# Graph attention with the running maximum found in two stages, and x loaded on one queue

## The edit

The first 24 of chunk 0's 32 steps use `early_top`, the maximum over the first three chunks of x, and sum into the second half of PSUM. The product of x's last chunk with W is made behind that maximum. The whole maximum is found while chunk 0 runs; steps 24 to 31 use it, with rows r loaded back from DRAM. ScalarE then saves the early sums scaled by `share`, scales 24 tiles of y by `drop`, and VectorE adds the early sums to the late ones. The weights, then five pieces of x, each laid out by itself, then the identity are loaded by SyncE's queue; before, ScalarE's queue loaded the weights with the identity in them.

```diff
-WARMING = 7
+WARM = 2 * P
+WARMING, WARMING_ON = 13, 2
+EARLY = STEPS - TILES
+PEAK_AT, TOP_AT, CUT_AT, TURNED_AT, SHARE_AT, HSUM_AT = 4, 7, 9, 13, 16, 27
+PE_TOP_AT, PE_TURN_AT, PE_HSUM_AT = 5, 10, 20
-PIECES = ((0, FIRST), (FIRST, ROWS), (ROWS, 2 * ROWS), (2 * ROWS, 3 * ROWS), (3 * ROWS, 4 * ROWS))
+PIECES = ((0, HALF), (HALF, ROWS), (ROWS, 2 * ROWS), (2 * ROWS, 3 * ROWS), (3 * ROWS, 4 * ROWS))
...
         def _(sp):
-            for i, (lo, hi) in enumerate(PIECES):
-                sp.dma_start(xT[:, lo:hi], x_cols[:, lo:hi]).then_inc(xT_landed[i], 16)
+            sp.dma_start(weights[:], packed).then_inc(w_landed, 16)
+            for i, piece in ((0, x_head), (1, x_next), (2, x_c1), (3, x_c2), (4, x_c3)):
+                lo, hi = PIECES[i]
+                sp.dma_start(xT[:, lo:hi], piece).then_inc(xT_landed[i], 16)
+            sp.dma_start(ident[:], identity).then_inc(ident_landed, 16)
...
         def _(pool):
+            pool.wait_ge(r_rows_ready, 1)
+            pool.dma_start(r_dram, r_turned_sb[:]).then_inc(r_stored, 16)
+            pool.wait_ge(r_stored, 16)
+            r_line = r_dram.rearrange("t p -> (t p)").unsqueeze(0)
+            pool.dma_start(r[:, 0:ROWS], r_line[:, 0:ROWS].broadcast_to([P, ROWS])).then_inc(own_r_landed, 16)
+            pool.dma_start(r[:, ROWS:N], r_line[:, ROWS:N].broadcast_to([P, N - ROWS])).then_inc(r_landed, 16)
...
         def _(act):
-            act.dma_start(weights[:], packed).then_inc(w_landed, 16)
...
+            def save_early():
+
+                act.wait_ge(log_drop_ready, 1)
+                nc.scalar.activation(drop[:], log_drop[:], ACT.Exp).then_inc(drop_ready, 1)
+                act.wait_ge(logs_ready, 4)
+                nc.scalar.activation(share[:], log_share[:], ACT.Exp, bias=log_drop[:]).then_inc(share_ready, 1)
+                act.wait_ge(share_ready, 1)
+                act.wait_ge(p_used, EARLY)
+                for n in range(TILES):
+                    e = nc.scalar.activation(early_sums[:, n, 0:YW], acc(1)[:, n, 0:YW], ACT.Copy, scale=share[:, n:n + 1])
+                e.then_inc(early_saved, 1)
+
+            def drop_y(group):
+
+                act.wait_ge(drop_ready, 1)
+                t = slice(group * TILES, (group + 1) * TILES)
+                nc.scalar.activation(y3[:, t, 0:YW], y3[:, t, 0:YW], ACT.Copy, scale=drop[:]).then_inc(y_dropped, 1)
...
             for piece, cols in enumerate(R_PIECES):
                 dve.wait_ge(r_raw, piece + 1)
                 last = piece == len(R_PIECES) - 1
                 weigh_piece(0, cols).then_inc(p_ready if last else piece_ready, 1)
+                if piece == 0:
+                    first_mask_of(1)
+                if piece == 1:
+                    copy_scores(CHUNKS - 1)
...
+                if c == 0:
+                    dve.wait_ge(early_saved, 1)
+                    nc.vector.tensor_tensor(early_sums[:, :, 0:YW], early_sums[:, :, 0:YW], a[:, :, 0:YW], ALU.add).then_inc(early_joined, 1)
...
+            for k in range(HALVED, STEPS):
+                if k % PAIR == 0:
+                    dve.wait_ge(mask_ready, k // PAIR + 1)
+                if k >= P_RING:
+                    dve.wait_ge(p_used, k - P_RING + 1)
+                if k == EARLY:
+                    dve.wait_ge(qf_ready, 1)
+                    dve.wait_ge(own_r_landed, 16)
+                if k < EARLY:
+                    weigh(early_r[:], k, early_q[:, k:k + 1])
+                else:
+                    weigh(r[:, 0:ROWS], k, q[:, k:k + 1])
...
-            for c in range(CHUNKS):
+            def sum_h(c):
...
+            for c in range(CHUNKS - 1):
+                sum_h(c)
+            pe.wait_ge(wa1_spread, 1)
+            pe.wait_ge(h_copied[1], 1)
+            pe.wait_ge(scores_copied, 2)
             sum_rows(0)
+            sum_rows(1)
             pe.wait_ge(consts_set, 1)
             pe.wait_ge(peak_set, 2)
-            nc.tensor.matmul(max_ps, ones_sq[:], peak[:], start=True, stop=True).then_inc(max_spread, 1)
-            sum_rows(1)
-            pe.wait_ge(top_found, 1)
+            nc.tensor.matmul(early_max_ps, ones_sq[:], peak[:], start=True, stop=True).then_inc(early_max_spread, 1)
             sum_rows(2)
+            sum_h(CHUNKS - 1)
...
+                if k == EARLY:
+                    pe.wait_ge(top_found, 1)
+                    pe.wait_ge(r_rows_ready, 1)
+                    pe.wait_ge(hsum_copied, 1)
+                pe.wait_ge(p_ready, k + 1)
+                add_up(0, k, tiles, y3[:, k, 0:YW], k in (0, EARLY)).then_inc(p_used, 1)
+                if k == PE_TOP_AT:
+                    pe.wait_ge(h_copied[CHUNKS - 1], 1)
+                    pe.wait_ge(peak_set, 3)
+                    nc.tensor.matmul(max_ps, ones_sq[:], peak[:], start=True, stop=True).then_inc(max_spread, 1)
...
+            for c in range(1, CHUNKS):
                 if c == 1:
-                    pe.wait_ge(hsum_copied, 1)
+                    pe.wait_ge(early_saved, 1)
+                    pe.wait_ge(y_dropped, 1)
```

More of the change, by code:

```diff
@@ L70 @@
 CUT = 2.0 ** 88
+LOG_CUT = 88 * float(np.log(2.0))
 OPEN = 1.0e27
@@ L73, with gat_layer @@
 FIRST = 2 * P
-PIECES = ((0, FIRST), (FIRST, ROWS), (ROWS, 2 * ROWS), (2 * ROWS, 3 * ROWS), (3 * ROWS, 4 * ROWS))
+PIECES = ((0, HALF), (HALF, ROWS), (ROWS, 2 * ROWS), (2 * ROWS, 3 * ROWS), (3 * ROWS, 4 * ROWS))
 R_PIECES = (slice(0, FIRST), slice(ROWS - FIRST, ROWS), slice(FIRST, ROWS - FIRST))
 Y_GROUP = 4
-def gat_layer(nc, x_rows, x_cols, packed, adj, out, r_dram):
+def gat_layer(nc, x_rows, x_head, x_next, x_c1, x_c2, x_c3, packed, identity, adj, out, r_dram):
     with ExitStack() as ctx:
@@ L88, in gat_layer @@
         xT = sb("xT", [P, N])
-        weights = sb("weights", [P, 3 * P + 4])
-        wT, a_sb = weights[:, 0:P], weights[:, P:P + 2]
-        w_ext, ident = weights[:, P + 2:2 * P + 4], weights[:, 2 * P + 4:3 * P + 4]
+        weights = sb("weights", [P, 2 * P + 4])
+        wT, w_ext = weights[:, 0:P], weights[:, P + 2:2 * P + 4]
+        ident = sb("ident", [P, P])
         ones_sq = sb("ones_sq", [P, P])
@@ L110, in gat_layer @@
         q = sb("q", [P, STEPS])
+        early_top = sb("early_top", [P, 1])
+        early_q_bias = sb("early_q_bias", [P, 1])
+        early_f_bias = sb("early_f_bias", [P, 1])
+        early_q = sb("early_q", [P, EARLY])
+        early_r = sb("early_r", [P, ROWS])
+        early_sums = sb("early_sums", [P, TILES, YS])
+        log_drop = sb("log_drop", [P, 1])
+        drop = sb("drop", [P, 1])
+        late_log = sb("late_log", [P, TILES])
+        early_log = sb("early_log", [P, TILES])
+        log_share = sb("log_share", [P, TILES])
+        share = sb("share", [P, TILES])
         r = sb("r", [P, N])
@@ L152, in last_sums_of, with h_sums, sums_of @@
             return ps[:, at:at + len(tiles) * LAST_SLOT].rearrange("p (n c) -> p n c", c=LAST_SLOT)
-        def sums_of(c, n):
+        def h_sums(c):
+            return acc(1 if c == 1 else 0)
+        def sums_of(c, k, n):
+            if c == 0 and k < EARLY:
+                return acc(1)[:, n]
             return last_sums_of(range(n, n + 1))[:, 0] if c == CHUNKS - 1 else acc(c)[:, n]
@@ L166, in gat_layer @@
         f = y3[:, :, P]
[L169 to L174, removed]
+        wa_ps = ps[:, BANK:BANK + HW]
+        early_max_ps = ps[:, 7 * BANK:7 * BANK + P]
+        max_ps = ps[:, 2 * BANK:2 * BANK + P]
+        s1_ps = (ps[:, 5 * BANK:5 * BANK + FIRST], ps[:, 6 * BANK - FIRST:6 * BANK], ps[:, 6 * BANK:7 * BANK])
+        r_turned_ps = ps[0:STEPS, 0:P]
+        hsum_ps = ps[:, BANK:BANK + P]
+        warm_ps = ps[:, 0:WARM]
         w_landed = sem("w_landed")
+        ident_landed = sem("ident_landed")
         xT_landed = [sem(f"xT_landed{c}") for c in range(len(PIECES))]
@@ L192, in gat_layer @@
         peak_set = sem("peak_set")
+        early_max_spread = sem("early_max_spread")
+        early_top_found = sem("early_top_found")
+        early_bias_ready = sem("early_bias_ready")
+        early_qf_ready = sem("early_qf_ready")
         max_spread = sem("max_spread")
@@ L196, in gat_layer @@
         qf_ready = sem("qf_ready")
+        log_drop_ready = sem("log_drop_ready")
+        drop_ready = sem("drop_ready")
+        logs_ready = sem("logs_ready")
+        share_ready = sem("share_ready")
+        early_saved = sem("early_saved")
+        early_joined = sem("early_joined")
+        y_dropped = sem("y_dropped")
         s1_summed = sem("s1_summed")
@@ L208, in gat_layer @@
         h_summed = sem("h_summed")
-        h_copied = [sem("h_copied_even"), sem("h_copied_odd")]
+        h_copied = [sem(f"h_copied{c}") for c in range(CHUNKS)]
         y_ready = sem("y_ready")
@@ L408, in _ @@
             scale_y(1).then_inc(y_ready, 1)
+            scale_y(2).then_inc(y_ready, 1)
+            scale_y(3).then_inc(y_ready, 1)
             def mask(s, landed):
@@ L440, in _, with whole_scores, turn_of_masks @@
             mask(3, 16)
[L441 to L444, removed]
```

(163 more changed lines are left out.)

117 lines of the change are left out of this document (26 added, 91 removed).

## The computation

```python
h = inp @ W                                   # (4096, 128)
s1 = h @ a[:128, 0]
s2 = h @ a[128:, 0]
e = leaky_relu(s1[:, None] + s2[None, :], 0.2)
att = softmax(where(adj > 0, e, -1e12), axis=1)   # adj: (4096, 4096) int32
x = layernorm(x + elu(att @ h))
```

## The kernel as it stood

| what | us |
|---|---|
| median of 3 runs | 254.62 (254.04 to 254.67) |
| the profiled execution | 254.94, its span 253.1 |
| TensorE matmul busy | 244.0 (96%) |
| VectorE busy | 209.6 (83%) |
| ScalarE busy | 148.7 (59%) |
| GpSimd busy | 33.9 (13%) |

### Profiler output for the unedited kernel

How to read it: one execution, slowest core, us unless ns; L and a number is a source line. 1 busy time by engine, 2 the same in 40 slices (tenths; PEclk the granted TensorE clock), 3 DMA queues, 4 the chain that set the end, 5 groups by cost and what they waited for, 6 DMA issues and landing times.

```text
span 253.1 us, 5601 instructions
## 1 busy us (share of the span) xinstructions
PE 244.0 (96%) x2136; PEld 239.6 (95%) x2136; DVE 209.6 (83%) x330; ACT 148.7 (59%) x140; POOL 33.9 (13%) x46
## 2 busy tenths in 40 slices
PE   8789999999999999999999999999999999999991
PEld 4759999999999999999999999999999999999991
DVE  1269888995699998997679998997679997998874
ACT  3789999853674963775630863776630863750352
POOL 0020001200003142000003132000003133000252
PEclk9999999999999999999999999999999999999997
DMA  6996999999999799999981199999991299600011
GB/s 209 364 427 250 427 368 355 416 407 413 425 421 422 284 410 414 328 377 426 396 319 69 67 370 432 337 404 425 391 325 73 54 388 400 238 6 0 0 54 32
DMA packets 12291, 75.44 MB, mean 298 GB/s; under 512 B 1377, under 2 KB 2417, under 8 KB 4081
## 3 DMA queue, kind: packets, MB, share of 16 engines
q1 hardware_dynamic: 10944, 69.74, 70.4%
q0 software_dynamic: 1184, 5.26, 5.1%
q10 hardware_dynamic: 144, 0.20, 0.3%
HBM read 73.07 MB, written 2.11 MB: 297 GB/s over the span
## 4 chain that ended last, share of the span: by engine, by line
PE 87%; DVE 4%; DMA 3%; issue 2%; ACT 2%; POOL 1%; SPq 0%; DVEq 0%; POOLq 0%
PE ps L803 85%; DMA xT<-x_cols 3%; PE ps L775 2%; DVE resid L723 1%; POOL rstd L347 1%; DVE stats L731 1%; DVE part_sum L717 1%; ACT exp_h L480 0%; ACT r L389 0%; ACT res L489 0%; DVE moments L735 0%; SPq L263 0%; DVE p_ring L555 0%; DVE num L711 0%; POOL minus_mean L343 0%
## 5 line engine op out<-in xcount | busy, mean ns | idle before, releaser
L803 PE MATMUL ps<-y,p_ring 128*128 (+1 forms) x1984 | 223.5, 275 | 0.8 <-ACT y L401 0.4
L803 PEld LDWEIGHTS ps<-y,p_ring 128*128 128x128 f32 x1984 | 222.3, 192 | 1.8 <-ACT y L401 0.8
L548 DVE SCALAR_TENSOR_TENSOR p_ring<-r,q,mask_ring 128x1024 f32<-128x1024 f32 x120 | 152.7, 1320 | 19.6 <-PE ps L803 12.3
L412 ACT ACTIVATE mask_ring<-adj_ring 128x2048 bf16<-128x2048 int32 x62 | 116.9, 1905 | 52.0 <-DVE p_ring L548 39.1
L314 POOL TENSOR_TENSOR h_new<-num,scale 128x1024 f32<-128x1024 f32 x3 | 8.4, 2798 | 106.7 <-issue 76.1
L427 ACT ACTIVATE exp_h<-h_new 128x1024 f32<-128x1024 f32 x3 | 3.2, 1059 | 24.7 <-POOL h_new L314 24.7
L620 DVE TENSOR_SCALAR res<-resid,moments,rstd 128x128 f32<-128x128 f32 x25 | 6.8, 341 | 5.4 <-POOL rstd L327 4.7
L401 ACT ACTIVATE y<-y 128x128 f32<-128x128 f32 x32 | 10.3, 392 | 0.0
L475 ACT ACTIVATE open_h<-ps 128x128 f32<-128x128 f32 (+1 forms) x6 | 1.9, 309 | 13.2 <-DVE floored L701 13.2
L775 PEld LDWEIGHTS ps<-weights,xT 128*128 128x128 f32 x64 | 7.3, 191 | 1.8 <-DMA xT<-x_cols 1.5
L775 PE MATMUL ps<-weights,xT 128*128 128x130 f32 x64 | 7.6, 278 | 1.3 <-DMA xT<-x_cols 1.3
(11 more groups left out here) (78 smaller groups left out, 70.7 us busy)
## 6 DMA issues: line engine op xcount, KB each, us to landing
adj_ring<-adj SPq DMA_DIRECT2D x63, 1024.0 KB, 7.4
x_sb<-x_rows POOLq DMA_DIRECT2D x4, 512.0 KB, 12.1
xT<-x_cols SPq DMA_DIRECT2D x3, 512.0 KB, 7.4
r<-r_dram POOLq DMA_DIRECT2D x1, 1536.0 KB, 11.1
out<-res POOLq DMA_DIRECT2D x3, 512.0 KB, 6.9
adj_ring<-adj SPq DMA_DIRECT2D x2, 512.0 KB, 10.0
xT<-x_cols SPq DMA_DIRECT2D x1, 384.0 KB, 4.2
out<-res SPq DMA_DIRECT2D x5, 64.0 KB, 1.6
```

Source lines behind the costliest of these rows:

```text
L412: nc.scalar.activation(mask_ring[:, s], adj_ring[:, s], ACT.Relu, scale=OPEN).then_inc(mask_ready, 1)
L548: nc.vector.scalar_tensor_tensor(p_tile, rows, q_col, m, ALU.max, ALU.min).then_inc(p_ready, 1)
L803: m = nc.tensor.matmul(sums_of(c, n)[:, 0:YW], p_of(c, k)[:, n * P:(n + 1) * P], y_tile, start=(first and slot == 0), stop=True, skip_grou ...
```

## Timing with the edit

The kernel needs nearly the same time, 0.46% more.

The kernel became slower: 255.48 us median of 20 runs (254.00 to 258.38) against 254.18 us (253.35 to 256.13, 20 runs). The ratio is 1.0046, 95% interval 1.0024 to 1.0067, some 1.2 us. The three longest executions of the changed kernel (257.94, 258.38 and 259.01 us) count as slow ones and stand outside the ratios; the first of them is shown further down for its clock.

The account below looks back on a forecast made before the run. TensorE bounds the kernel from about 19 us; its stream begins about 1.3 us earlier, less up to 0.46 us for the second maximum's matmul: net about 0.9 us, perhaps 0.3 more from smaller front transfers. Predicted 253.5 us, 252.5 to 254.6.

Parts of the forecast that it names:

- The front: Ahead of TensorE's stream: first maximum about 1.5 us sooner, near 14.0 us, and the stream beginning about 1.3 us earlier.
- the second maximum's matmul: In TensorE's stream: an added matmul for the later maximum, said to cost up to 0.46 us.
- x lands later behind the weights: At the kernel's start: x delayed on one queue shared with the weights, part of the slower case giving 256 us.
- the mending is hidden: From 34 us on: the mending fits VectorE's and ScalarE's idle time, 6.6 and 12.4 us to 75 us, 7.6 and 26.2 behind.
- The way to the other side: Late x, and waits for copied r or saved sums stalling TensorE 2 to 3 us before step 24 or chunk 1; slower 0.13.
- The extra half megabyte: Loading the first chunk's rows: falls where the DMA share is 1.00, but lands steps before it is used.

## Afterwards

### Why the prediction was wrong

It foresaw 253.5 us (252.5 to 254.6), a gain at the front of which 0.9 us is kept, and held it most likely that the kernel becomes faster. The kernel took 255.48 us instead of 254.18. In what follows, the mending is what the change adds behind chunk 0's early steps: ScalarE saves the early sums and scales 24 tiles of y, and VectorE adds the early sums to the late ones. The totals are VectorE's instructions that turn chunk 0's sums into num and scale.

**The front was right in kind, and its size was off.** The prediction let TensorE's unbroken stream begin 1.3 us sooner and took off up to 0.46 us for the second maximum's matmul. Counted from TensorE's first pass on x's second kilorow (rows 1024 to 2047), the stream begins 10.67 us later in the profile of before and 8.86 to 9.05 us later in the seven profiles with the new front: 1.80 us sooner in the changed kernel. The matmul takes 0.22 us of the stream. That would be a net of 1.6 us, but with the whole of the mending left out the kernel took 253.76 us against 254.08, 0.3 us less by the medians and 0.8 by the ratio (0.9968, 0.9946 to 0.9990). That the ratio comes near the predicted 0.9 is thus partly luck. Where the rest goes is not shown. The passes on x's second kilorow began anywhere between 7.02 and 8.85 us with the new front, and before's one profile (8.31 us) is of an execution 0.76 us above its median; that x lands later behind the weights, which the prediction named as a danger, would fit, and no run tests it. The granted clock was 1.00 up to 20 us in all eight profiles, so the shorter warming cost no clock there.

**The step that failed is that the mending is hidden**, which was argued from idle time: VectorE had 6.6 us and ScalarE 12.4 us idle between 34 and 75 us, and 7.6 and 26.2 us from there to 136. Idle time in a window is not slack in a chain. Chunk 0's end is one serial chain through three engines (totals on VectorE, h_new on GpSimd, exp_h on ScalarE, residual and moments on VectorE, rstd on GpSimd, normalisation on VectorE), and the weights of step 15 of chunk 1 stand behind it. Before, VectorE began to make these weights 78.96 us behind the start of TensorE's stream; by the four profiles in which TensorE waited for them, it would have had to wait if they began some 82.4 us behind it. So the slack was an estimated 3.4 us. The change spent that and more, in three ways:

- VectorE's addition of the early sums makes the chain 1.27 us longer.
- Because the totals then read from SBUF, h_new takes 6.39 us in place of 2.80, which makes the chain 1.38 us longer and leaves ScalarE idle for 9.22 us in front of exp_h, where it was 3.52.
- The chain begins 2.46 us later against TensorE's stream: 60.90 us behind its start instead of 58.22, less the 0.22 us of the second maximum's matmul, which delays TensorE too. Of this, 1.6 us is not the mending but the earlier stream itself, which the totals do not follow. Counted from the first pass on x's second kilorow, they begin 68.89 us later before, and 68.72 and 68.62 us later in the two kernels without ScalarE's share; there as before, ScalarE waited for adj ahead of every mask between 60 and 77 us, 0.56 us or longer. The other 0.9 us comes with ScalarE's saving and scaling: in the five kernels that have them, the totals begin 69.42 to 71.20 us later, 69.77 in the profiled execution of the changed kernel.

1.27 + 1.38 + 2.46 = 5.11 us against 3.4 us of slack: TensorE waited 1.70 us. (The limit is itself read from the waits, so this sum shares the wait out among its causes; that they are its causes is shown by the runs that follow.) That wait is the main cause of the measured outcome. With the mending in full the kernel took 255.38 us in the same comparison (1.0049 of before); with the addition alone left out, and totals from PSUM, 253.30 us (0.9960, 0.9943 to 0.9978), and TensorE had no wait. With the addition kept and only its result put into PSUM the kernel took 253.95 us (0.9985, 0.9959 to 1.0012); with the addition left out and the totals still from SBUF 253.45 us (0.9961); without ScalarE's share 253.94 us (0.9994). By the ratios, each part taken away brings back 1.4 to 2.3 us. The parts do not add up in time, because they spend one slack between them; in the length of the chain they do add up.

**The long executions go with a lower clock.** In 8 of the 32 executions of the changed kernel TensorE's mean granted clock was 0.992 of full speed or lower, and these took 256.32 to 259.01 us; the other 24 have a median of 255.04 us. In the 118 executions of before and of the five other kernels whose clock is on record it was never below 0.993. One of the eight has a profile, and there the clock fell behind the wait (last section); for the other seven this is not shown.

**The way to the other side was half seen.** The prediction named a stall of 2 to 3 us and 256 us for it, but looked for it before step 24 or at the start of chunk 1, where the copied rows of r and the saved sums are waited for. These were there in time; the stall came 15 steps into chunk 1, from VectorE.

**The extra half megabyte** for the first chunk's rows was taken as hidden, and it is: without ScalarE's share the totals come no later behind x than before. The earlier demand for adj is not met, which is the 1.6 us of slack above; alone it made TensorE wait for nothing.

What stays open: the executions of the changed kernel spread from 254.00 to 259.01 us, and only two of them have a profile.

### What to carry to other kernels

Work put beside a saturated engine is free only within the slack of the chain that it joins, and that is read from the order of the instructions, not from busy shares: measure from the chain's start to the instruction that the saturated engine will wait for. Before an earlier start is counted as gained, ask which later meeting point has to come earlier too. And when a sum moves from PSUM to SBUF, look at what VectorE and GpSimd do right behind it.

### What was not expected of the hardware

**Which of VectorE and GpSimd goes first.** GpSimd's h_new (num times scale, 128 x 1024) takes 2.79 to 2.81 us or 6.39 us and nothing between, in 24 instances of eight profiles. It is long exactly in the four of them (one in each of four profiles) for which the totals read num's operands, h_sum and the sums, both from SBUF; with sums in PSUM it is short, with the addition or without. In the short case the first of the four weighs (VectorE's instructions that make the weights of a step) takes 1.28 us from 79.61 us on, the second takes 2.92, as the timeline of before shows, and h_new ends 1.75 us behind the first.

```profile
80.81 2.92 DVE L548 SCALAR_TENSOR_TENSOR p_ring<-r,q,mask_ring 128x1024 f32<-128x1024 f32 x1
```

In the long case no weigh is longer, and h_new ends 1.76 us behind the last. The Trainium skill ("SBUF — State Buffer", Who interferes with whom) says that a VectorE instruction with two SBUF inputs contends with a GpSimd instruction that reads SBUF, and that one with at most one such input, outside the two-port modes, does not. The traces agree with the first, as a weigh reads r and mask_ring from SBUF and either it or h_new took longer; the second no run here tests. Why GpSimd gets its turn behind one weigh in the one case and only behind the last of four in the other, no run here shows; it went with the operands of the instructions ahead of the weighs.

**A wait can cost more than its length.** In one execution of the changed kernel, of 257.94 us, TensorE's wait was 2.27 us long, and its granted clock was lower behind it. Windows of that execution (start and end us, length, busy us of TensorE with its passes first, the clock third from the end), and last the window behind the wait of 1.70 us in the changed kernel's other profile:

```profile
101.60:103.90 2.30, 0.03 (x1) 0.00 (x0) 2.30 (x6) 0.10 (x1) 0.63 (x1) 0.99 1.02 431
103.90:107.40 3.50, 3.49 (x17) 3.50 (x18) 3.50 (x4) 2.94 (x2) 0.00 (x0) 0.52 1.02 364
107.50:108.00 0.50, 0.50 (x7) 0.50 (x6) 0.50 (x1) 0.50 (x1) 0.00 (x0) 1.00 0.90 369
...
102.50:106.00 3.50, 3.50 (x31) 3.50 (x32) 3.50 (x4) 2.94 (x2) 0.00 (x0) 1.00 1.02 332
```

For some 3.5 us it ran at 1.2 GHz, the lower of its two levels, but for a small part (0.52): 17 passes, where 3.50 us at the full clock held 31 behind the wait of 1.70 us. At 41.00 us for 369 passes, the 14 passes that are missing are an estimated 1.6 us on top of the wait. It fits the two executions: they lie 3.0 us apart, of which 0.80 us is the later start of the stream and 0.57 the longer wait.
